# Filler products on TensorE in three waits of a four-layer graph network kernel

### Which function is being tuned?

```python
# x (8, 1024, 128) f32, adj (8, 1024, 1024) int 0/1; one graph for each core
h = relu(layernorm(x)); x = x + gated_graph(h, adj)      # 3 rounds of A^T (h W_l), then a GRU cell
h = relu(layernorm(x)); x = x + attention(h, adj)        # 8 heads of 16, softmax of q k / 4 under the mask, then Wo, bo
h = relu(layernorm(x)); x = x + gat(h, adj, a2, W2)      # leaky-relu scores f1[i] + f2[j], softmax, elu
h = relu(layernorm(x)); x = x + gat(h, adj, a3, W3)      # the same, relu
```

### What was edited?

Thirteen fillers ahead of the first state products, seven ahead of the turn of the second layer's normalised tiles, and two ahead of each of the last three row products of the lead. The six fillers after the lead become three, and the wait for `vsum_saved` moves ahead of these last three row products.

```diff
-WARM_START, WARM_TOPS, WARM_SCORES, WARM_NORM, WARM_HALF = 21, 8, 6, 20, 10
+WARM_START, WARM_FOLD, WARM_QKV, WARM_TOPS, WARM_AHEAD, WARM_SCORES, WARM_NORM, WARM_HALF = 21, 13, 7, 8, 2, 3, 20, 10
@@
                 if l == 0:
 
+                    keep_warm(WARM_FOLD, 2, qp[:, 0, :])
                     pe.wait_ge(wfold_ready, LAYERS)
                     for h in range(2):
                         pe.wait_ge(S["hT_ready"], h + 1)
@@
             pe.wait_ge(S["sumsq_saved"], 1)
             lone_rows(1)
+            keep_warm(WARM_QKV, 2)
             turn_out(1)
@@
             keep_warm(WARM_TOPS, LATER_ROWS)
             next_rows(1)
             value_sums()
-            next_rows(AHEAD)
+            next_rows(ROW_BANKS)
             pe.wait_ge(S["vsum_saved"], 1)
+            for _ in range(AHEAD - ROW_BANKS):
+                keep_warm(WARM_AHEAD, 7)
+                next_rows(1)
             keep_warm(WARM_SCORES, 7)
```

### What did one profiled run look like?

The page is one execution under the profiler, slowest core; times in us unless marked ns, Lnnn a source line. Parts: engine busy times, 40 slices in busy tenths (PEclk is TensorE's granted clock), DMA queues, the critical chain, the costliest instruction groups (busy, mean ns, idle before and its releaser), DMA issues.

```text
span 323.0 us, 4719 instructions; the slowest of 8 cores (315.3 to 323.0 us)
## 1 busy us (share of the span) xinstructions
PE 301.1 (93%) x1630; PEld 123.6 (38%) x1636; DVE 220.0 (68%) x593; ACT 175.3 (54%) x306; POOL 50.6 (16%) x43
## 2 busy tenths in 40 slices
PE   8499899998899899999999999999999999989994
PEld 3244344344342111222222222221835567445674
DVE  2963756437578765888888897960657957778762
ACT  1404515243555322878888887876116785167770
POOL 4603947912200100000000000000060001100000
PEclk9979999999799755999999999999999999999999
DMA  6998016060004100000000000010000000000010
GB/s 171 319 316 226 39 30 230 0 132 3 1 0 121 29 0 1 2 2 3 0 5 0 2 1 3 17 25 11 0 2 0 0 2 1 0 0 2 0 36 32
DMA packets 5861, 14.23 MB, mean 44 GB/s; under 512 B 1087, under 2 KB 2370, under 8 KB 5838
## 3 DMA queue, kind: packets, MB, share of 16 engines
q1 hardware_dynamic: 5838, 13.93, 15.0%
HBM read 10.73 MB, written 0.52 MB: 35 GB/s over the span
## 4 chain that ended last, share of the span: by engine, by line
PE 66%; DVE 16%; issue 7%; ACT 4%; DMA 4%; SPq 1%; POOL 1%; DVEq 0%
PE banks L1052 9%; PE banks L1150 9%; PE banks L1381 7%; PE banks L1122 7%; PE banks L979 6%; PE banks L934 3%; PE banks L968 3%; DMA q_rows<-maxrow 3%; DVE h_parts L559 2%; PE banks L1288 2%; PE banks L1129 2%; DVE work L670 2%; PE banks L1291 2%; DVE xn L466 2%; PE banks L989 2%
## 5 line engine op out<-in xcount | busy, mean ns | idle before, releaser
L851 ACT ACTIVATE work<-banks,shrink 128x512 f32<-128x512 f32 x128 | 79.1, 687 | 35.6 <-PE banks L1129 35.3
L559 DVE CUSTOM_DVE_ANT_0 h_parts<-banks,noedge 128x512 bf16<-128x512 f32 x128 | 81.7, 688 | 19.8 <-PE banks L1052 18.3
L1052 PE MATMUL banks<-k_rows,q_rows 48*128 48x512 f16 x128 | 45.4, 415 | 2.3 <-DVE rowmax L559 2.1
L1129 PE MATMUL banks<-q_rows,k_rows 50*128 50x512 f16 x128 | 43.5, 400 | 0.0
L1150 PE MATMUL banks<-work,vp 128*32 128x512 f32 x256 | 40.9, 626 | 0.4 <-ACT work L851 0.4
L357 POOL TENSOR_TENSOR rstd<-var,minus_half 128x4 f32<-128x4 f32 x8 | 8.0, 1016 | 173.8 <-DVE var L460 173.8
L1381 PE MATMUL banks<-wh,work 128*128 128x129 f32 x256 | 35.0, 285 | 0.0
L382 POOL TENSOR_SCALAR noedge_t<-stage 128x1024 bf16<-128x1024 int32 x8 | 29.5, 3684 | 22.7 <-DMA stage<-in_adj_t 22.2
L1381 PEld LDWEIGHTS banks<-wh,work 128*128 128x128 f32 x256 | 30.4, 191 | 5.3 <-issue 3.6
L670 DVE SCALAR_TENSOR_TENSOR work<-banks,fcol,work 128x512 f32<-128x512 f32 x32 | 23.3, 748 | 10.3 <-PE banks L1288 10.3
L1122 PE MATMUL banks<-noedge_t,identb_s 64*64 64x512 bf16 x128 | 27.9, 432 | 0.3
(11 more groups left out here) (191 smaller groups left out, 382.4 us busy)
## 6 DMA issues: line engine op xcount, KB each, us to landing
stage<-in_adj SPq DMA_DIRECT2D x8, 512.0 KB, 12.2
stage<-in_adj_t SPq DMA_DIRECT2D x8, 512.0 KB, 6.9
crossed<-noedge_t SPq DMA_DIRECT2D x2, 512.0 KB, 6.0
late_s<-in_late_pack SPq DMA_DIRECT2D x1, 995.5 KB, 17.1
gru_s<-in_gru_pack SPq DMA_DIRECT2D x1, 643.0 KB, 7.6
q_rows<-qp SPq DMA_DIRECT2D x6, 96.0 KB, 3.3
k_rows<-kp SPq DMA_DIRECT2D x6, 96.0 KB, 3.4
xs<-in_x SPq DMA_DIRECT2D x1, 512.0 KB, 4.4
```

What stands on the lines that cost most here:

```text
L559: v.tensor_tensor_reduce(junk[:, n % 2, 0:HALF], psum[:, bank, :], noedge[:, t, halves[h]], 1.0, LOWEST, ALU.add, ALU.max, rowmax[:, h, hp ...
L851: a.activation(work[:, n % PROBS, :], psum[:, score_at(n), :], ACT.Exp, scale=shrink[:]).then_inc(S["prob_ready"], 1)
L1052: return mm(psum[:, slot_bank(slot_at[use]), :], q_rows[rows, hp, t * P:(t + 1) * P], k_rows[rows, hp, halves[h]], start=True, stop=True)
L1129: mm(psum[:, score_at(n), :], k_rows[rows, hp, kt * P:(kt + 1) * P], q_rows[rows, hp, halves[half]], start=False, stop=True, skip_group_ch ...
```

### How fast was the old version?

| | before |
|---|---|
| time, median of 3 (range) | 325.43 us (323.94 to 325.97) |
| the profiled execution: time, span of its slowest core | 324.58 us, 323.0 us |
| spans of the eight cores | 315.3 to 323.0 us |
| busy: PE, DVE, ACT, POOL | 93%, 68%, 54%, 16% |
| chain that ended last: PE, DVE, issue, ACT, DMA | 66%, 16%, 7%, 4%, 4% |

### What was predicted before the run?

Bound: TensorE's clock on the slowest core. Sum: 325.4 - 5.3 (falls) - 1.8 (start) - 0.6 (turn) = 317.7 us, lifted to 318.3 us for some chance of a core still falling; range 315.3 to 324.0.

### Did it help?

| | before | after |
|---|---|---|
| time, median of 4 (range) | 324.98 us (323.94 to 325.97) | 315.72 us (315.12 to 316.33) |
| the profiled execution: time, span of its slowest core | 324.58 us, 323.0 us | 315.12 us, 313.6 us |
| spans of the eight cores | 315.3 to 323.0 us | 311.2 to 313.6 us |

A forecast was written before the change was run, and what follows sets the result against it.

The forecast's parts named there:

- main cause: Score steps: TensorE's clock on the slowest core falls to half after a lead paced by VectorE; fillers there hold it, 5.3 us.
- 5.3 us for the falls of the clock: Score steps: if the clock holds, core 1 (317.7 us) becomes slowest in place of core 2 (323.0 us): 5.3 us less.
- 1.8 us for the start's fillers: Start: with 13 fillers, eight state products take about 3.5 us at full clock instead of 5.40, gaining 1.8 us.
- 0.6 us allowed for a core that still falls: Whole kernel: some chance of a core still falling lifts the likeliest time from 317.7 to 318.3 us.
- the prediction's way to a slower kernel: Lead's end: three fillers for six let more cores fall and half-clock pairs delay row products: 327.5 us; slower by over 1%: 0.06.
- Some core is likely to fall in every execution: Score steps: core 4, with nearly the same activity, kept its clock, so falling is a matter of phase; no size given.
- The condition that the edges be ready: Start: the 1.8 us gain comes only if the edges for the first aggregate are ready in time.
- half of 1.3 us for the seven fillers ahead of the turn: Turn: six products after it take 2.6 us instead of 3.89, up to 1.3 us, counted half, as 0.6 us.
- the turn itself stays sparse: Turn: the reason given for counting only half of the gain of up to 1.3 us.
- Nearly nothing is delayed: Lead: two fillers last about 0.43 us at full clock, fitting between row products issued 0.61 us apart.

### Why was the prediction right in its main cause and short in its sizes?

The prediction gave 318.3 us, 7.1 less than before; 315.72 us were measured, 9.3 less, with 9.7 less in the second pair of medians (325.27 and 315.55). The steps that failed are terms of its sum: 5.3 us for the falls of the clock, measured 6.4; 1.8 us for the start's fillers, measured 2.6 to 2.8; and 0.6 us allowed for a core that still falls, measured nothing. These three make up the 2.6 us between 318.3 and 315.7.

**The main cause was named rightly: the slowest core's TensorE fell to half clock for about 20 us in the score steps (a long fall), and the change in the lead, the row products issued ahead of these steps, stops that.** With the lead changed and the other two places left without fillers the kernel took 318.96 us instead of 325.33, and none of 80 spans of a core had a mean clock under 0.97; in the kernel before 64 of 228 had, and took 323.0 us on the mean, the others 315.6. With the lead alone changed the mean span is 315.7 us: its fillers make no core faster than an unfallen one was, they only take the falls away. With the lead as before and the other two places filled, two of four executions took 322 us, with four cores at a mean clock of 0.968 that look like long falls, and five of eight cores of the profiled one fell for some 4 us at the end of the lead, although the clock had been full up to there. So the cause lies in the lead and not in the clock lost earlier.

**Which part of the lead's change does it is shown for the short falls alone (those over within some 4 us).** With pairs of fillers between the last row products none of 40 profiled cores fell in the lead; with the waits empty and the other two places filled, 10 of 16 did. But the long falls also stayed away, in all 48 cores, with the same nine fillers behind empty waits. Whether they hang on the place of the fillers, on their number or on chance is open. That three fillers in place of six just ahead of the scores let more cores fall there, the prediction's way to a slower kernel, did not happen.

**"Some core is likely to fall in every execution" held.** In the kernel before 28% of the cores fell; if they fall independently, 1 - 0.72^8 = 93% of the executions have one, and 26 of 29 did. The Trainium skill, TensorE: Matmul & The Clock Gate, section "What's actually happening", says that the window of the monitor which sets the clock does not restart with the kernel, so that the point of the change varies. The runs fit that: the same core of the same kernel fell in one execution and not in the next, and of eight cores with the same idle times in the lead two had a long fall.

**The first mis-sized term: 5.3 us for the falls.** It was the difference between the slowest core and the slowest unfallen one in one profile, 323.0 and 317.7 us. Over 22 executions the kernel before took 325.33 us, and with the lead alone changed 318.96 us: the term is 6.4 us. The three of its executions without a long fall, 318.75, 318.92 and 320.03 us, agree. In a typical execution one to three cores fall, and the time is the latest of them, not the mean fallen core.

**The second: 1.8 us for the thirteen fillers at the start.** They are worth 2.6 to 2.8 us: the changed kernel without them took 318.31 us. The 1.8 us came from the state products of the core that was slowest before, 5.24 us from the first of them to the first aggregate; but once the falls are gone that core no longer sets the time. Over the eight cores the stretch took 4.93 to 6.47 us and takes 3.53 to 3.54 now, and the core next in line, 317.7 us, had the 6.47: 2.9 us to gain and not 1.7. The prediction had named this core as the next slowest and yet took the term from the other's rows. The condition that the edges be ready was met; the aggregate started at once.

**The third: half of 1.3 us for the seven fillers ahead of the turn.** About right: 0.65 us as added to the lead's fillers (318.96 to 318.31 us), some 0.4 us as taken from the changed kernel (315.96 us in the executions with no disturbed die). The reason given, that the turn itself stays sparse, was wrong. With the fillers the clock held on every core (4.46 to 4.47 us up to the first row product, where it took up to 6.16). The gain is small because, without them, one to four of eight cores kept the clock anyway. With the lead changed and these fillers in place, one to three of eight cores had a short fall of 1.3 us in the first score steps in each of three profiles, and none in the two without them; that this gives part of the gain back fits the spans and is not shown.

**The allowance of 0.6 us for a core that still falls was not needed.** None of 64 spans of the changed kernel had a long fall. A short fall of 1.3 us in the first score steps remains on one of eight cores in either of its two profiles.

**"Nearly nothing is delayed" was wrong in its reason.** The pairs of fillers were to fit between row products 0.61 us apart. The first pair does: it stands in the wait of 0.58 us, and the row products on its two sides start 0.95 us apart with it and without it. The other two widen 0.61 us to 0.86, so the last row product is 0.5 us later. A pair of 0.43 us and the row product's 0.22 would need only 0.65 us; the timeline after shows 0.32 us from the row product to the pair and 0.54 from the pair to the next row product, some 0.1 us more at each change between the two shapes. Three fillers fewer behind it give that back: the lead took 17.55 us with its fillers alone, and 17.70 us on a core of the kernel before that kept its clock. With the same nine fillers all behind the last row product the kernel took 317.31 us, 1.6 us more.

### What carries over to other kernels?

- When all cores run the same program and the slowest sets the time, a loss that strikes one core in four by chance is a loss in nine executions of ten (26 of 29 here); look at every core's clock and span, and size the gain from executions with and without the loss, not from one profile.
- Put fillers into the waits themselves, and take some away behind them: six in the waits and three fewer behind left the lead no longer than before (17.55 us for 17.70), and the same nine all behind the waits cost 1.6 us.
- Once the worst core is mended, another sets the time; take the later terms of the sum from that core's rows (2.9 us at the start here, where the worst core's rows gave 1.8).

### What did the runs show of the hardware?

A fall of the clock can last far longer than the sparse stretch ahead of it. Core 3 of the kernel before, stretches (window, length, busy PE, PEld, DVE, ACT, POOL, granted clock, DMA share, GB/s):

```profile
108.00:112.00 4.00, 4.00 (x15) 0.65 (x13) 2.69 (x9) 1.40 (x3) 0.00 (x0) 0.50 0.00 0
...
120.00:124.00 4.00, 4.00 (x15) 0.65 (x11) 2.17 (x8) 0.74 (x2) 0.00 (x0) 0.50 0.00 1
124.00:128.00 4.00, 4.00 (x19) 0.66 (x18) 1.94 (x7) 1.31 (x3) 0.00 (x0) 0.61 0.00 0
128.00:132.00 4.00, 4.00 (x34) 1.02 (x32) 3.71 (x13) 3.60 (x8) 0.00 (x0) 1.00 0.00 0
```

TensorE is counted as busy for all of it and yet stays at 1.2 GHz, half of its 2.4, for 20 us; in the same kernel the fall at the start is over by 23 us, after some 3 to 7. The masks, scores and row products of the score steps use 48 to 64 of the array's 128 rows and the products with the values 32 of its columns, while the state products and those of the first aggregate, at the start, use all of it; whether that makes the difference was not tried. Nor is it settled why, with nine fillers behind the lead's empty waits, there were only short falls.

The long fall of core 2 came after idle times of 0.58 us and less, with TensorE busy for two thirds of the stretch ahead (2.66 us of 4). Core 0 had the same idle times and the same 2.66 us, and kept its clock.

The price of a product at the two levels: the thirteen fillers of 512 columns in a row took 2.97 us at full clock, some 0.22 us each; of the six that took 2.59 us, those at half clock started 0.43 us apart. The Trainium skill, TensorE: Matmul & The Clock Gate, section "Wait — 56ns, not 53.3ns?", gives 215.7 ns (full clock) and 426.7 ns (half) from start to start for 512 columns; the traces agree.
